# Seven routing sets, one group scattered per step, the halves of the row statistics joined by GpSimd, and a new order of all steps

## The diff under test

Four things. VectorE no longer joins the even and odd halves of the statistics; GpSimd does so in `inverse_root`, with eight operations for a group where it had four, and the root is kept twice, times 2 and times -1. The routing sets become seven, of 2, 3, 3, 3, 2, 2 and 1 groups, where they were eight of 4, 4, 2, 2, 1, 1, 1 and 1. `SCATTER` names one group per step, but for the steps of groups 12 and 15, which have two. And every engine has a new order of its pieces within a step, with a new order of uses of the two PSUM banks; VectorE's first statistics, for one, belong to group i-2 in its step i, and the queries' bank use has a lag of 3 where it was 4. The orders are shown here for GpSimd in full and for TensorE and VectorE in part; ScalarE's is reordered in the same way.

```diff
--- before.py
+++ after.py
-USES = [("pvT3", 7), ("vA", 6), ("q", 4), ("aoT", 7), ("vB", 6), ("x2", 7), ("kv0", 4), ("pv0", 6), ("kv1", 4),
-        ("nd0", 4), ("nd1", 4), ("xn2T", 5), ("cT", 4), ("xnT", 3), ("hs", 4), ("q2T", 5), ("kp0", 3),
-        ("kp1", 3), ("pvT0", 6), ("pv1", 6), ("xn3T", 7), ("pvT1", 6), ("lg", 7), ("pv2", 6), ("k2T", 4),
-        ("pvT2", 6), ("pv3", 6), ("ranks", 7)]
+USES = [("pv3", 7), ("pvT3", 7), ("vA", 6), ("aoT", 7), ("xnT", 3), ("x2", 7), ("vB", 6), ("kv0", 4),
+        ("kv1", 4), ("nd0", 4), ("nd1", 4), ("pv0", 6), ("xn2T", 5), ("cT", 4), ("q2T", 5), ("hs", 4),
+        ("pvT0", 6), ("xn3T", 7), ("kp0", 3), ("lg", 7), ("pv1", 6), ("kp1", 3), ("q", 3), ("pvT1", 6),
+        ("ranks", 7), ("pv2", 6), ("k2T", 4), ("pvT2", 6)]
 LAST = NG + 7
 
-BATCHES = [(0, 4), (4, 8), (8, 10), (10, 12), (12, 13), (13, 14), (14, 15), (15, 16)]
+BATCHES = [(0, 2), (2, 5), (5, 8), (8, 11), (11, 13), (13, 15), (15, 16)]
 ENDS = {e - 1: k for k, (s, e) in enumerate(BATCHES)}
 ROWS = 8
-SCATTER = {3: [0], 4: [1], 5: [2], 6: [3], 7: [4], 8: [5], 9: [6, 8], 10: [7, 9], 11: [10], 12: [11, 12], 13: [13], 14: [14], 15: [15]}
+SCATTER = {1: [0], 2: [1], 4: [2], 5: [3], 6: [4], 7: [5], 8: [6], 9: [7], 10: [8], 11: [9], 12: [10, 11], 13: [12], 14: [13], 15: [14, 15]}
...
+        rs = sb("rs", [P, T, 2])
...
+        part_sums, hpart_sums, part_sums2, part_sums3 = (sb(f"part_sums_{name}", [P, T, 6]) for name in ("1", "h", "2", "3"))
+        two_less = sb("two_less", [P, T, 2])
...
             def body(i):
                 g = i - 7
                 if 0 <= g < NG:
+                    by_values(g, 3, 0)
+                    by_values(g, 3, 1)
+                g = i - 6
+                if 0 <= g < NG:
+                    scores(g, 2)
+                g = i - 7
+                if 0 <= g < NG:
                     output_T(g, 3)
                 g = i - 6
                 if 0 <= g < NG:
-                    weights_T(g, 0, 1)
+                    values2_A(g)
+                g = i - 7
+                if 0 <= g < NG:
+                    heads_T(g)
+                g = i - 6
+                if 0 <= g < NG:
                     weights_T(g, 0, 2)
-                    values2_A(g)
+                g = i - 3
+                if 0 <= g < NG:
+                    x_T(g)
+                g = i - 7
+                if 0 <= g < NG:
+                    heads_out(g)
+                g = i - 6
+                if 0 <= g < NG:
+                    values2_B(g)
+                    weights_T(g, 1, 0)
+                    scores(g, 3)
                 g = i - 4
                 if 0 <= g < NG:
-                    queries(g)
-                g = i - 6
-                if 0 <= g < NG:
-                    weights_T(g, 1, 0)
+                    state(g, 0)
+                g = i - 6
+                if 0 <= g < NG:
                     weights_T(g, 1, 1)
-                g = i - 7
-                if 0 <= g < NG:
...
-                    act.activation(dst(b), src(b), ACT.Identity, bias=shift[:, b:b + 1], scale=rs[:, b:b + 1])\
+                    act.activation(dst(b), src(b), ACT.Identity, bias=shift[:, b:b + 1], scale=rs[:, b, 0:1])\
...
-            def inverse_root(dst, shift, mv, eps, moments, part, ready, used, g):
-
-                pool.wait_ge(moments, g * T + T)
+            def inverse_root(dst, shift, st, work, eps, stats, part, ready, used, g):
+
+                both, apart, apart2, spread, root = work[:, :, 0:2], work[:, :, 2], work[:, :, 3], work[:, :, 4], work[:, :, 5]
+                even_odd = st[:].rearrange("p b (o c) -> p b o c", o=2)
+                pool.wait_ge(stats, g * T + T)
                 at_least(pool, used, g * T)
-                pool.tensor_scalar(shift[:], mv[:, :, 0], -1.0, None, ALU.mult)
-                pool.tensor_scalar(dst[:], mv[:, :, 1], eps, None, ALU.add).then_inc(part, 1)
-                pool.wait_ge(part, g + 1)
-                pool.tensor_tensor(dst[:], dst[:], expo[:, 0:T], ALU.pow).then_inc(ready, 1)
+                pool.tensor_tensor(both, even_odd[:, :, 0, 1:3], even_odd[:, :, 1, 1:3], ALU.add)
+                pool.tensor_tensor(apart, even_odd[:, :, 0, 1], even_odd[:, :, 1, 1], ALU.subtract)\
+                    .then_inc(part, 1)
+                pool.wait_ge(part, 4 * g + 1)
+                pool.tensor_scalar(spread, both[:, :, 1], 4.0 / P, 4.0 * eps, ALU.mult, ALU.add)
+                pool.tensor_tensor(apart2, apart, apart, ALU.mult).then_inc(part, 1)
+                pool.wait_ge(part, 4 * g + 2)
+                pool.tensor_tensor(spread, spread, apart2, ALU.add).then_inc(part, 1)
+                pool.wait_ge(part, 4 * g + 3)
+                pool.tensor_tensor(root, spread, expo[:, 0:T], ALU.pow).then_inc(part, 1)
+                pool.wait_ge(part, 4 * g + 4)
+                pool.tensor_tensor(dst[:], bc(root, 2, 2), two_less[:], ALU.mult).then_inc(ready, 1)
                 pool.wait_ge(ready, 2 * g + 1)
-                pool.tensor_tensor(shift[:], shift[:], dst[:], ALU.mult).then_inc(ready, 1)
+                pool.tensor_tensor(shift[:], both[:, :, 0], dst[:, :, 1], ALU.mult).then_inc(ready, 1)
...
             pool.wait_ge(bo_ready, 1)
 
             def body(i):
+                g = i - 7
+                if 0 <= g < NG:
+                    gates(g)
+                g = i - 6
+                if 0 <= g < NG:
+                    inverse_root(rs3, shift3, st3, part_sums3, EPS, stats3, rs3_part, rs3_ready, xn3_ready, g)
                 g = i - 4
+                if 0 <= g < NG:
+                    key_blocks(g, 0)
+                    keep_x1(g)
+                    key_blocks(g, 1)
+                g = i - 1
+                if 0 <= g < NG:
+                    inverse_root(rs, shift, st, part_sums, EPS, stats, rs_part, rs_ready, xn_ready, g)
+                g = i - 4
+                if 0 <= g < NG:
+                    key_blocks(g, 2)
+                g = i - 2
+                if 0 <= g < NG:
+                    add_bd(g)
+                g = i - 3
+                if 0 <= g < NG:
+                    inverse_root(hrs, hshift, hst, hpart_sums, EPS_ATTN_LN, hstats, hrs_part, hrs_ready, hn_ready, g)
+                    add_beta(g)
+                g = i - 4
+                if 0 <= g < NG:
+                    key_blocks(g, 3)
+                g = i - 3
                 if 0 <= g < NG:
                     times_gamma(g)
                     residual1(g)
                 g = i - 7
                 if 0 <= g < NG:
-                    gates(g)
-                g = i - 4
-                if 0 <= g < NG:
-                    inverse_root(rs2, shift2, mv2, EPS, moments2, rs2_part, rs2_ready, xn2_ready, g)
-                g = i - 3
-                if 0 <= g < NG:
-                    add_beta(g)
-                g = i - 1
-                if 0 <= g < NG:
-                    inverse_root(rs, shift, mv, EPS, moments, rs_part, rs_ready, xn_ready, g)
-                g = i - 6
-                if 0 <= g < NG:
-                    inverse_root(rs3, shift3, mv3, EPS, moments3, rs3_part, rs3_ready, xn3_ready, g)
-                g = i - 4
-                if 0 <= g < NG:
-                    key_blocks(g, 1)
-                g = i - 2
-                if 0 <= g < NG:
-                    add_bd(g)
-                g = i - 4
-                if 0 <= g < NG:
-                    keep_x1(g)
-                g = i - 3
-                if 0 <= g < NG:
-                    inverse_root(hrs, hshift, hmv, EPS_ATTN_LN, hmoments, hrs_part, hrs_ready, hn_ready, g)
-                g = i - 4
-                if 0 <= g < NG:
-                    key_blocks(g, 2)
-                    key_blocks(g, 3)
-                g = i - 7
-                if 0 <= g < NG:
                     scatter(g)
                 g = i - 3
                 if 0 <= g < NG:
-                    key_blocks(g, 0)
+                    inverse_root(rs2, shift2, st2, part_sums2, EPS, stats2, rs2_part, rs2_ready, xn2_ready, g)
 
...
-            def moments_of(src, st, mv, sem_stats, sem_moments, used, g):
+            def halves_of(src, st, sem_stats, used, g):
 
                 at_least(dve, used, 2 * g)
                 for b in range(T):
                     dve.bn_stats(st[:, b, :], src(b)).then_inc(sem_stats, 1)
-                for b in range(T):
-                    wait_apart(dve, sem_stats, g * T + b + 1)
-                    dve.bn_aggr(mv[:, b, :], st[:, b, :]).then_inc(sem_moments, 1)
 
             def moments1(g):
                 dve.wait_ge(x_in[g % 4], (g // 4 + 1) * 16)
-                moments_of(tile_of(g), st, mv, stats, moments, rs_ready, g)
+                halves_of(tile_of(g), st, stats, rs_ready, g)
 
             def keys_and_values(g, half):
                 after(dve, filled, f"kv{half}", g - 1)
...
             def body(i):
                 g = i - 6
                 if 0 <= g < NG:
-                    bounded(g, 2)
+                    maxima(g, 1)
```

(178 more changed lines are left out.)

118 lines of the change are left out of this document (16 added, 102 removed).

## The computation

```python
def _layernorm(x, axis=-1, eps=1e-05):
    m = jnp.mean(x, axis=axis, keepdims=True)
    v = jnp.var(x, axis=axis, keepdims=True)
    return (x - m) / jnp.sqrt(v + eps)
...
# linear attention (q, k = elu + 1), then its own normalization with eps 1e-12, gamma and beta
kv = jnp.einsum('nshd,nshm->nhmd', k, v)
z = 1.0 / jnp.einsum('nlhd,nhd->nlh', q, k.sum(axis=1) + EPS_ATTN)
ctx = jnp.einsum('nlhd,nhmd,nlh->nlhm', q, kv, z).reshape(b, s, h)
...
# experts
top_v, top_i = jax.lax.top_k(probs, K)
for k in range(K):
    onehot = jax.nn.one_hot(eid, E, dtype=jnp.int32)
    pos = jnp.take_along_axis(jnp.cumsum(onehot, axis=0), eid[:, None], axis=1)[:, 0] - 1
    keep = pos < C
    slot = jnp.where(keep, eid * C + pos, E * C)
    h = jax.nn.gelu(jnp.einsum('ech,ehf->ecf', expert_in, w1), approximate=False)
    y = jnp.einsum('ecf,efh->ech', h, w2)
    out = out + tok * (gate * keep)[:, None]
...
x = x + _L0_attn_ref(_layernorm(x), ...)
x = x + _L0_xattn_ref(_layernorm(x), ctx_768, ...)
x = x + _L0_ffn_ref(_layernorm(x), ...)
```

## The kernel as it stood

| | us |
|---|---|
| median of three runs | 969.29 |
| the profiled execution's own time | 968.84 |
| its span in the profile | 967.1 |
| PE (TensorE) busy | 792.4 |
| DVE (VectorE) busy | 671.5 |
| ACT (ScalarE) busy | 596.4 |
| POOL (GpSimd) busy | 573.5 |

### One profiled run, no edit

The page is one execution under the profiler, slowest core; times in us unless marked ns, Lnnn a source line. Parts: engine busy times, 40 slices in busy tenths (PEclk is TensorE's granted clock), DMA queues, the critical chain, the costliest instruction groups (busy, mean ns, idle before and its releaser), DMA issues.

```text
span 967.1 us, 24324 instructions
## 1 busy us (share of the span) xinstructions
PE 792.4 (82%) x6739; PEld 667.4 (69%) x6739; DVE 671.5 (69%) x1859; ACT 596.4 (62%) x1213; POOL 573.5 (59%) x759
## 2 busy tenths in 40 slices
PE   2578998997999987997867789519999999999960
PEld 1456776675777766775645657409999999999960
DVE  1477999989998998999767888334555455555544
ACT  2357787876788875875836567205666666666630
POOL 7354545555777887786868787553555454544540
PEclk9679999999999998999979889658999999999985
DMA  9921110110111011011202001332222223333339
GB/s 217 393 79 16 17 16 2 16 16 1 26 29 38 26 29 24 27 28 24 48 13 61 12 24 40 116 86 60 69 68 66 68 54 86 104 97 99 100 90 307
DMA packets 125882, 65.13 MB, mean 67 GB/s; under 512 B 65627, under 2 KB 119105, under 8 KB 125536
## 3 DMA queue, kind: packets, MB, share of 16 engines
q1 hardware_dynamic: 106800, 41.15, 17.4%
q0 software_dynamic: 8704, 17.00, 5.4%
q10 hardware_dynamic: 10288, 5.89, 2.1%
HBM read 33.29 MB, written 31.75 MB: 67 GB/s over the span
## 4 chain that ended last, share of the span: by engine, by line
PE 48%; DVE 25%; issue 11%; POOL 7%; ACT 5%; DMA 3%; SPq 0%; DVEq 0%; POOLq 0%; ACTq 0%
PE S L411 14%; PE PT L422 13%; PE bank L584 6%; DVE S L1441 5%; DVE z L1452 4%; PE bank L712 4%; POOL expert_rows L1287 4%; PE S L672 2%; DVE z L1462 2%; PE bank L402 2%; PE bank L590 1%; PE PT L693 1%; DVE kvb L1375 1%; DVE cx L1417 1%; DVE rdn L1415 1%
## 5 line engine op out<-in xcount | busy, mean ns | idle before, releaser
L477 POOL DMA_INDIRECT y_rows<-x_hg,xt x144 | 142.1, 987 | 149.4 <-DVE x_hg L436 130.3
L411 PE MATMUL S<-xtT,hs_hn 128*128 128x128 f32 x1152 | 158.2, 281 | 0.1
L1287 POOL DMA_INDIRECT expert_rows<-row,slot x128 | 132.4, 1035 | 39.9 <-issue 37.1
L422 PE MATMUL PT<-xb_xbeta,z 128*128 128x128 f32 x1152 | 152.9, 276 | 0.0
L411 PEld LDWEIGHTS S<-xtT,hs_hn 128*128 128x128 f32 x1152 | 141.3, 193 | 4.5 <-issue 2.6
L422 PEld LDWEIGHTS PT<-xb_xbeta,z 128*128 128x128 f32 x1152 | 141.1, 193 | 0.0
L463 ACT COPY xb_xbeta<-w_s 128x512 f32 x144 | 89.0, 618 | 77.6 <-PE PT L422 63.5
L712 PE MATMUL bank<-w_s,v 128*64 128x128 f32 (+1 forms) x1536 | 102.5, 282 | 21.6 <-DVE xs L1482 18.0
L443 DVE COPY hs_hn<-w_s 128x512 f32 x144 | 61.6, 428 | 81.0 <-PE S L411 44.7
L465 ACT ACTIVATE z<-S 128x512 f32<-128x512 f32 x144 | 86.0, 597 | 49.4 <-PE S L411 49.4
L712 PEld LDWEIGHTS bank<-w_s,v 128*64 128x64 f32 (+1 forms) x1536 | 86.0, 140 | 33.3 <-issue 27.4
(11 more groups left out here) (188 smaller groups left out, 1519.3 us busy)
## 6 DMA issues: line engine op xcount, KB each, us to landing
xt<-expert_rows SPq DMA_DIRECT2D x144, 65.5 KB, 1.8
y_rows<-zeros SPq DMA_DIRECT2D x16, 512.0 KB, 6.3
xs<-x SPq DMA_DIRECT2D x16, 256.0 KB, 3.9
w_s<-w SPq DMA_DIRECT2D x2, 2048.0 KB, 9.3
qT_cT<-y_rows SPq DMA_DIRECT2D x16, 256.0 KB
w_s<-y_rows SPq DMA_DIRECT2D x16, 256.0 KB, 4.3
out<-w_s ACTq DMA_DIRECT2D x16, 256.0 KB, 5.0
y_rows<-x_hg,xt POOLq DMA_INDIRECT x144, 2.3
```

What stands on the lines that cost most here:

```text
L411: ins = pe.matmul(S[:, slot % 4, c * BLK:(c + 1) * BLK], w1_e[:, slot % 2, c * P:(c + 1) * P], xtT[:, slot % 2, :], start=True, stop=True)
L422: ins = pe.matmul(PT[slot % 2][:, 0:P], hT[:, slot % 4, c * BLK:(c + 1) * BLK], w2_e[:, slot % 2, c * P:(c + 1) * P], start=(c == 0), stop ...
L477: pool.indirect_dma_start(out=y_rows[kt], out_offset=bass.IndirectOffsetOnAxis(ap=xt[:, slot, P:P + 1].bitcast(U32), axis=0), in_=ys[:, sl ...
L1287: pool.indirect_dma_start(out=expert_rows, out_offset=bass.IndirectOffsetOnAxis(ap=slot[:, k % 4, v, n:n + 1], axis=0), in_=row[:, g % ROW ...
```

## Forecast, written ahead of the run

GpSimd was to become the limit of a plain step at 31.3 us; 969 - 18 (pairs) - 5 (set) - 4 (ramp) - 3 (set-ending steps) + 6 (GpSimd time) = 945 us, 80% between 922 and 968 us.

## Measured

The edit hardly moved the run time (-0.39%).

The kernel takes 964.92 us (median of 20 runs, 960.56 to 968.47) where the kernel before takes 969.12 us in the same comparison: a ratio of 0.9961, 95% interval 0.9945 to 0.9976. That is a gain of 4 us where 24 were forecast. The time lies near the upper end of the range of 922 to 968 us, within 1% of the kernel before, and not faster by over 1% as forecast.

A forecast was written before the change was run, and what follows sets the result against it.

The forecast's parts named there:

- GpSimd as the limit of a plain step: First part, plain steps: 3.6 us of added operations bring GpSimd to 31.3 us, making it the limit; step near 31.5 us.
- The way to a slow kernel: GpSimd's small operations take 0.3 us each with waits, 4.8 us per step; kernel 985 us; slower by over 1%: 0.12.
- The step that failed: Plain steps stay near 31.5 us, from 31.6 us; more GpSimd time costs 6 us, in steps with gates.
- extra GpSimd time: Steps with gates: more GpSimd time costs 6 us.
- VectorE's relief: 2.5 us less VectorE work per step buys little in plain steps; 4 us in ramp, 3 us in steps ending a set.
- the pairs: Groups 6 and 8, then 7 and 9, no longer scattered together in full steps: about 9 us in each of two, 18 us.
- the ramp: First seven steps: VectorE's shorter work counts there and gives 4 us.
- One set less gives 5 us: Routing sets: one set of eight removed, up to 9 us, gives 5 us because its work is partly hidden.

## Afterwards

### Why the prediction was wrong

**The main cause.** The change gained 4 us and not 24 because moving the joins (of the even and odd halves of each row's statistics) from VectorE to GpSimd cost about 18 us of what the rest of it gained. With the joins alone put back on VectorE, the kernel takes 946.56 us, 22 us under the kernel before, against 964.92 us for the whole change. With four idle operations of 0.206 us then added on GpSimd behind each inverse root, 16 in a step, it takes 961.99 us, though nothing reads them: about 14 of the 18 us are lost again. The joins cost time because GpSimd has none left: in a plain step of the changed kernel, 32.1 us long, its waits show no other engine, and its gaps are 2.3 us between its scatters and 1.9 us of less than 0.1 us each between operations.

**GpSimd as the limit of a plain step: right, and its price right.** The prediction put four more operations per inverse root at 0.9 us, 3.6 us per step, and a plain step near 31.5 us. The inverse root grew by a median of 0.96 us (1.93 to 2.89 us), and plain steps take 31.3 and 32.2 us. The way to a slow kernel that the prediction named, small operations of 0.3 us each with their waits and 985 us in all, did not come: the four cost 0.24 us each. Its sum does not hold as worded either: 16 steps that each lose 2 to 3 us more than is given back end over 1000 us, and 985 us comes out only with 2.5 us lost in each and some 24 us given back taken off.

**The step that failed: what that limit costs.** The prediction compared the new plain step only with the old one of 31.6 us, called it unchanged, and booked 6 us of extra GpSimd time, in the steps with gates alone. Without the joins, the new orders run a plain step in 30.6 us, and the steps that end a set in 37.6 us where the whole change needs 39.6 us. Over 15 steps that is 480.7 against 501.8 us in the traces. In the old orders, too, the joins alone made plain steps of 31.6 into 34.0 and 34.2 us and the kernel 981.22 us, 12 us slower. The term was 6 us. With the two terms for VectorE's relief, 4 and 3 us, the prediction had the move of the joins as a gain of 1 us; measured, it is a loss of 18 us in the new orders and 12 us in the old ones.

**No term for the new orders.** The prediction said nothing of what the orders themselves bring. The new sets and scatters in the old orders gave nothing (969.34 us, ratio 1.0002); together with the new orders and without the joins they gave 22 us. That the prediction had 23 us for these parts (18 for the pairs and 5 for the set) is luck: in the trace without the joins the pairs give 21.9 us and the ramp 4.9 us, the steps that end a set cost 5.0 us more and the tail 9.0 us more, and the other steps, plain ones of 30.6 us for 31.6 us among them, give 10.2 us that no term foresaw. New orders with the old sets were not run, so how much the orders give alone stays open.

**VectorE's relief: right that it buys little, wrong where it was booked.** The prediction gave it 4 us in the ramp and 3 us in the steps that end a set. The ramp did shorten by 4.6 us, but it is as short with the joins on VectorE (104.6 against 104.9 us), so that gain belongs to the rest of the change. The steps that end a set got longer by the move, not shorter. VectorE had 26.8 us of work in a 32.1 us step; with 28.1 us of work, in the kernel with idle operations, the step was no longer (31.9 us).

**The pairs: gained as forecast, and taken back elsewhere.** The prediction gave 18 us for no longer scattering two groups in a full step. The two steps of 41.9 and 43.2 us stood 21.9 us over plain steps of 31.6 us, and they are gone. But the set of groups 10 and 11 had ended behind those scatters unseen, and the four sets of one group fell in steps where the pipeline drains. "One set less gives 5 us" had the wrong sign: before, three sets showed, with 6.0, 8.3 and 6.0 us over a plain step; after, five do, with 4.4, 7.9, 8.0, 7.7 and 5.8 us. That is 33.8 against 20.3 us, 13.5 us more with one set fewer; with the joins on VectorE it is 25.3 us, so 5.0 us of it are the sets' own and 8.5 us the joins'. The old kernel with its pairs merely moved to the drain shows both effects: its 15 steps shrank by 17.7 us, one of the two steps still took 37.2 us for that set, its tail grew by 23.6 us, and the whole took 973.07 us against 968.24 us.

**The tail: not in the sum.** From the last residual add to the first matmul of the experts it is 43.6 us after and 33.8 us before. Group 13's scatter was put one step later, behind an inverse root that waits for the last group's statistics; GpSimd idles 6.8 us there and then gives out 24 scatters where it gave out 16 after an idle time of 6.4 us. Splitting the last set of two groups left the tail at 43.9 us, so what is left is the place of the scatter in GpSimd's program; that is read from the trace, and no run moved it back.

**How the terms add up in the traces** (before to after): ramp 4.6 us less, pairs 21.9 us less, sets 13.5 us more, other steps 2.4 us more, tail 9.8 us more, experts 0.4 us more; together 0.4 us less, and the medians 4.2 us less, as the profiled execution was a long one. The joins' cost lies in the steps' terms: without them the 15 steps are 27.1 us shorter than before, and not 6.0 us.

The Trainium skill bears on this. Its page "GPSIMD Engine Reference", section 3.1, counts the dispatch of an instruction among the differences between the two engines, since it passes two software stages on GpSimd and one on VectorE. The traces agree in direction, and do not isolate dispatch: a join of four or eight columns is nearly all fixed cost on GpSimd, 0.20 us for either width, and a VectorE operation on twelve columns takes 0.16 us. Four more operations on GpSimd, 0.96 us more for the inverse root, replace four aggregations on VectorE of 0.155 us each, 0.62 us.

### What to carry to other kernels

Before work is moved off an engine that is 90% busy, add up the receiving engine's step with its gaps. GpSimd, busy 25.3 us of 31.6 us, looked as if it had 6.3 us free, but 2.3 us were gaps between scatters and 1.2 us gaps between small operations. That left 2.8 us, all of it in waits for VectorE, for 3.8 us of new work. A change of parts that pull opposite ways is tried with each part taken out; here the same change without its joins is 18 us faster. And to price "one fewer" of something periodic, count those that show in the step lengths, not those that exist: a long queue on another engine can hide several, and they come back when it is shortened.

### What the hardware showed that was not expected

Small GpSimd operations were longer than 0.20 us when they stood at some places of the step: the first addition of the joins took 0.202 us in the mean for the statistics of linear attention and 0.360 us for the other three (single ones 0.75 us), and one multiplication of the old form, in the kernel with the joins back on VectorE, 0.77 us instead of 0.20 us. The trace of the changed kernel shows what these places have in common. From 100 to 620 us GpSimd has 327 two-input operations of four or eight columns, the power function left out. Of these, 34 started while VectorE was in one of three instructions: the minimum over `z` (128x1232, one input), or one of the two that read both inputs from SBUF, for `kk` and `qT`. Each of the 34 ended 57 to 69 ns after that VectorE instruction had ended, and took 0.33 to 0.85 us; none of the other 293 took over 0.23 us. One of the 34, with the instruction that it met (start, length):

```profile
317.33 0.75 POOL L1242 TENSOR_TENSOR part_sums<-st 128x8 f32<-128x8 f32 x1
```

```profile
316.84 1.18 DVE L1485 TENSOR_SCALAR z<-z 128x1232 f32<-128x1232 f32 x1
```

The minimum itself took between 0.78 and 1.19 us there, and up to 2.43 us in the kernel before. The page "GPSIMD Engine Reference" of the Trainium skill, section 8, says that GpSimd shares its SBUF interfaces with VectorE, and that VectorE's instructions with two SBUF inputs or in a mode that uses both ports contend with it. The trace agrees for `kk` and `qT`; whether the minimum runs in such a mode is not shown, and no run moved these operations apart. Such longer operations count as busy: in the plain step of 32.1 us the excess over the median length of each kind adds up to an estimated 1.8 us of GpSimd's 27.9 us. It is 1.9 us in the plain step before and 2.2 us in that with the joins back on VectorE, so it does not explain what the joins cost.

GpSimd's power function has a price per column: 1.04 us for 128x4, 1.7 us for 128x8 and 2.3 us for 128x12, so it is the largest single part of an inverse root.
